# Boundary and slot order, row places and kept norms on GpSimd, value weighting in two halves, final stage with eight buffer sets and identity products

## The diff under test

- **TensorE, attention.** `vproj` goes ahead of `weighted` in turn 8, `x2T_` behind `tok` in turn 1.
- **VectorE, attention.** The first half of `values` is done in turn 8 of the step before instead of turn 0. `keep`, a copy of the norm's factors, goes to the end of GpSimd's `norm2`. `places` keeps only its two additions from PSUM; the rest of it (a product with the mask, three halving additions, a conversion) is the new function `place` on GpSimd, called in turn 0 of the next step, ahead of the scatter. `places` no longer waits for `routed_cols`.
- **ScalarE, attention.** In turn 3 `attn_out` stands first, and `probsT` goes behind `scaled` and `q_hi`.
- **Boundary.** `shifted_bias` goes behind all steps; the addition that uses it goes behind the table. In step 33 the two halves of image 30's scatter stand in turns 0 and 8 (they stood together in turn 7, ahead of the masks of image 31). The first two tiles' weight copies (`weights`) are made ahead of the tile loop, and ScalarE calls a gelu on a dummy column behind its last step.
- **Final stage.** Eight buffer sets, six images ahead. TensorE forms the sum of the two results as products with an identity (`sums`), and residual plus bias as a product with an identity that has a row of ones below it (`kept_rows`; the bias lies in row 98 of each residual buffer, put there by eight small transfers at the end of the experts). VectorE's `sum3` and `sum3y` become one addition from PSUM, GpSimd's `residual3` is gone, `output` reads PSUM. In `slots` the order on VectorE changes; on ScalarE it doesn't.

```diff
@@ norm2 (GpSimd)
+                pool.wait_ge(S["rstd2"], b + 1)
+                g_.tensor_tensor(kept[:, bass.ds(b, 1)].rearrange("p a n t -> p (a n) t"), nr2[:],
+                                 one3[:].unsqueeze(1).broadcast_to([R, 2, NT]), ALU.mult).then_inc(S["kept_norm"], 1)
@@ new on GpSimd
+            def place(j, par):
+                st = S["pos_steps"]
+                pool.wait_ge(S["pos"], j + 1)
+                g_.tensor_tensor(sl[:], mk[:], ps_[:].unsqueeze(1).broadcast_to([R, 2, NT, NE]), ALU.mult
+                                 ).then_inc(st, 1)
+                pool.wait_ge(st, 4 * j + 1)
+                for n, half in enumerate((4, 2, 1)):
+                    g_.tensor_tensor(sl[:, :, :, 0:half], sl[:, :, :, 0:half], sl[:, :, :, half:2 * half], ALU.add
+                                     ).then_inc(st, 1)
+                    pool.wait_ge(st, 4 * j + 2 + n)
...
+                g_.tensor_copy(slu[:, par], sl[:, :, :, 0]).then_inc(S["slots"], 1)
@@ step (GpSimd)
-                    if u == (0 if has["res"] else 7) and has["late"]:
+                    if u == 0 and has["late"]:
+                        place(i - 3, 1 - par)
+                    if u == 0 and has["late"]:
                         scatter(i - 3, 1 - par, 0)
-                    if u == (1 if has["res"] else 7) and has["late"]:
+                    if u == 1 and has["late"] and has["res"]:
                         scatter(i - 3, 1 - par, 1)
...
+                    if u == 8 and has["late"] and not has["res"]:
+                        scatter(i - 3, 1 - par, 1)
@@ step (ScalarE)
-                    if head:
+                    if u == 3 and has["res"]:
+                        attn_out(i - 1)
+                    if head and u != 3:
                         probsT(*head)
...
+                    if head and u == 3:
+                        probsT(*head)
@@ places (VectorE)
                 dve.wait_ge(S["rank_ps"], j + 1)
-                dve.wait_ge(S["routed_cols"], j + 1)
+                if not below(j, 1):
+                    dve.wait_ge(S["slots"], j)
+                    dve.wait_ge(S["pos_read"], j)
@@ step (VectorE)
+                    if u == 8 and has["emb"]:
+                        values(i + 1, 1 - par, 0)
                     if u == 0 and has["attn"] and has["res"]:
-                        for half in range(2):
-                            values(i, par, half)
+                        values(i, par, 1)
@@ final stage
-            slots(sp, B, [(2, load_image), (-2, store)])
+            slots(sp, B, [(6, load_image), (-2, store)], ring=UE)
-            slots(pool, B, [(0, norm3), (0, residual3)])
+            slots(pool, B, [(0, norm3)], ring=UE)
-            slots(act, B, [(0, normed3), (-1, scale3)])
+            slots(act, B, [(0, normed3), (-1, scale3)], ring=UE)
-            slots(dve, B, [(3, stats_back), (0, sum3), (-2, scale3), (0, sum3y), (-2, output), (0, stats3)])
+            slots(dve, B, [(3, stats_back), (-2, scale3), (0, sum3), (-2, output), (0, stats3)], ring=UE)
+            def sums(k, p):
+                pe.wait_ge(S[f"in{p}"], 6 * (k - p) + 48)
+                if not below(k, 4):
+                    pe.wait_ge(S["t3"], k - 3)
+                o = PS[0:R, p % 4, 0:w].rearrange("p (t d) -> p t d", t=NT)
+                for choice in range(2):
+                    last = mm(o, idn[0:R, 0:R], RES[p][:, :, choice, :], start=(choice == 0), stop=(choice == 1))
+                last.then_inc(S["sum_ps"], 1)
+            def kept_rows(k, p):
...
+                mm(PS[0:R, 4 + p % 4, 0:w].rearrange("p (t d) -> p t d", t=NT), sumb[:], H3b[p], start=True, stop=True
+                   ).then_inc(S["res_ps"], 1)
+            slots(pe, B, [(0, sums), (-1, kept_rows)], ring=UE)
```

More of the change, by code:

```diff
@@ L57 @@
 UP = 4
+UE = 8
 SMALL = {
@@ L204, in early_fusion_kernel @@
         adr = sb("adr", [1, 3, NE])
-        cmp_, cda = (stage[0:1, i, 0:TILES * NE].rearrange("p (n e) -> p n e", e=NE) for i in range(2))
+        cmp_, cda = (AT[0:1, 2 * i:2 * i + 2].rearrange("p h c n -> p (h c n)")[:, 0:TILES * NE].rearrange(
+            "p (n e) -> p n e", e=NE) for i in range(2))
         tio = sb("tio", [1, 2, TILES])
@@ L294, in steps, with slots @@
                 peeled(i)
-        def slots(eng, total, stages, by_expert=()):
+        def slots(eng, total, stages, by_expert=(), ring=UP):
             ahead = [a for a, _ in stages]
@@ L307, in peeled @@
                     if 0 <= s + a < total:
-                        stage_(s + a, (s + a) % UP, *([expert(s + a)] if stage_ in by_expert else []))
-            for s in range(-max(ahead), 2 * UP):
+                        stage_(s + a, (s + a) % ring, *([expert(s + a)] if stage_ in by_expert else []))
+            for s in range(-max(ahead), 2 * ring):
                 peeled(s)
@@ L325, in load_experts @@
                     eng.reg_load(regs, tab[0:1, 0, bass.ds(s + first, len(regs))])
-            load_experts(0, 2 * UP)
-            with eng.Fori(2 * UP, total - 2 * UP + 1, UP) as s:
-                for u in range(UP):
+            load_experts(0, 2 * ring)
+            with eng.Fori(2 * ring, total - 2 * ring + 1, ring) as s:
+                for u in range(ring):
                     if u == 0:
@@ L331, in slots @@
                     if u == 2:
-                        load_experts(0, s + UP)
+                        load_experts(0, s + ring)
                     for a, stage_ in stages:
-                        stage_(s + (u + a), (u + a) % UP,
+                        stage_(s + (u + a), (u + a) % ring,
                                *([halves[u // 2][2][u + a]] if stage_ in by_expert else []))
-            for s in range(total - UP, total - min(ahead)):
+            for s in range(total - ring, total - min(ahead)):
                 peeled(s)
@@ L395, in _ @@
             slots(sp, TILES, [(0, load_tile)])
+            sp.wait_ge(S["w_sb"], TILES)
+            for p in range(UE):
+                sp.dma_start(H3b[p][R:R + 1], outb[0:1].unsqueeze(1).broadcast_to([1, NT, D])
+                             ).then_inc(S["bias_row"], 16)
             for u in range(UP):
@@ L594, in _ @@
             steps(pool, step)
+            place(B - 1, 1)
             scatter(B - 1, 1, 0)
@@ L767, in step @@
                         x2_T(i - 2)
-                    if u == 3 and has["res"]:
-                        attn_out(i - 1)
                     if u == 5 and has["rout"]:
@@ L1108, in weights, with later_weights @@
                 v.tensor_copy(W1[:, u % 2], w1hl[:, :, bass.ds(e * FH, FH)]).then_inc(S["w_sb"], 1)
+            for first in range(2):
+                weights(first, first, dve.value_load(tab[0:1, 0, first:first + 1], min_val=0, max_val=NE - 1))
+            def later_weights(t, u, e):
+                if not below(t, 2):
+                    weights(t, u, e)
             def split(t, u):
@@ L1334, in step @@
                 for u in range(NU):
-                    if u == 4 and not has["attn"] and has["res"]:
-                        shifted_bias()
                     head = behind(i, u, 3, has)
@@ L1365, in step @@
                             qk(i + 1, u - 6, 1)
+                    if u == 1 and has["rout"]:
+                        x2T_(i - 2, par)
                     if u == 4 and has["res"]:
```

119 lines of the change are left out of this document (59 added, 60 removed).

## The computation

```python
h = tok(x, L0_tok_w, L0_tok_b)                 # (32, 196, 128)
h = concatenate([h, txt], axis=1)              # (32, 273, 128)
h = h + attn(layernorm(h), ...)
h = h + ffn(layernorm(h), ...)

# attn: 8 heads of 16; rope on q and k
logits = einsum('bhid,bhjd->bhij', q, k) * scale
logits = einsum('bhij,gh->bgij', logits, w_pre)    # heads mixed
attn = softmax(logits)
attn = einsum('bhij,gh->bgij', attn, w_post)       # mixed again
out = einsum('bhij,bhjd->bhid', attn, v) @ w_out.T + b_out

# ffn: 8 experts, two for each token
xn = layer_norm(x, ln_g, ln_b)
top_p, top_i = top_k(softmax(xn @ Wg), 2)
o = gelu(xn @ W1[e] + b1[e]) @ W2[e] + b2[e]
return layer_norm(x + sum of the two weighted o, out_g, out_b)
```

## Where the time went without the edit

| | |
|---|---|
| median of 3 runs | 1492.24 us (1491.61 to 1493.64) |
| the profiled execution | 1497.27 us, its span 1495.4 us |
| TensorE busy | 1242.3 us (83%) |
| ScalarE busy | 1021.6 us (68%) |
| VectorE busy | 949.0 us (63%) |
| GpSimd busy | 852.1 us (57%) |
| mean granted TensorE clock | 0.935 of 2.4 GHz |

### Profiler output for the unedited kernel

How to read it: one execution, slowest core, us unless ns; L and a number is a source line. 1 busy time by engine, 2 the same in 40 slices (tenths; PEclk the granted TensorE clock), 3 DMA queues, 4 the chain that set the end, 5 groups by cost and what they waited for, 6 DMA issues and landing times.

```text
span 1495.4 us, 34349 instructions
## 1 busy us (share of the span) xinstructions
PE 1242.3 (83%) x8194; PEld 1064.1 (71%) x8195; DVE 949.0 (63%) x3348; ACT 1021.6 (68%) x3007; POOL 852.1 (57%) x1653
## 2 busy tenths in 40 slices
PE   5899999999999999999999999998199999995000
PEld 4677777777777777777777777777099999994000
DVE  4776667767677676677666776663245454444887
ACT  2687878778777878787787877874055555553665
POOL 2135545555555655556555555553546666665998
PEclk9999999999999999999999999997589999998555
DMA  5001110101101011010111010100222222221554
GB/s 227 18 27 39 48 31 30 34 30 51 34 30 34 30 49 36 30 34 30 39 42 34 30 34 30 35 18 17 61 68 76 76 79 74 77 78 54 156 158 128
DMA packets 69455, 82.29 MB, mean 55 GB/s; under 512 B 11626, under 2 KB 59725, under 8 KB 68898
## 3 DMA queue, kind: packets, MB, share of 16 engines
q1 hardware_dynamic: 57216, 57.16, 13.2%
q0 software_dynamic: 11328, 19.07, 4.1%
q10 hardware_dynamic: 866, 5.55, 0.9%
HBM read 52.08 MB, written 30.65 MB: 55 GB/s over the span
## 4 chain that ended last, share of the span: by engine, by line
PE 41%; POOL 21%; issue 18%; DVE 12%; ACT 4%; POOLq 1%; DMA 1%; DVEq 1%; SPq 1%; ACTq 0%
PE PS L1411 9%; PE PS L1174 6%; PE PS L1258 5%; PE PS L1220 4%; PE PS L1398 3%; PE PS L1399 2%; PE PS L1400 2%; POOL rs L626 2%; DVE nmax L923 2%; POOL nr L507 2%; DVE VP L890 2%; POOL cf L525 2%; DVE bst L845 2%; POOL EK L495 2%; DVE sl L982 2%
## 5 line engine op out<-in xcount | busy, mean ns | idle before, releaser
L1220 PE MATMUL PS<-kT,qs 128*128 128x273 f32 x1024 | 280.1, 396 | 2.2 <-ACT E L668 1.8
L1258 PE MATMUL PS<-AT,VP 128*128 128x273 f32 x1024 | 278.4, 394 | 0.0
L923 DVE TENSOR_REDUCE nmax<-PS 128x2 f32<-128x546 f32 (+1 forms) x288 | 206.1, 715 | 73.1 <-PE PS L1220 73.1
L668 ACT ACTIVATE E<-PS,nmax 128x273 f32<-128x273 f32 x512 | 243.4, 483 | 11.8 <-DVE nmax L923 9.1
L556 POOL DMA_INDIRECT dram_routed<-xr,slu x192 | 189.5, 987 | 64.8 <-issue 64.8
L1220 PEld LDWEIGHTS PS<-kT,qs 128*128 128x128 f32 x1024 | 184.1, 190 | 36.1 <-issue 2.9
L607 POOL DMA_INDIRECT dram_results<-arena,du x152 | 166.3, 1094 | 64.2 <-issue 54.6
L695 ACT COPY AT<-PS 128x512 f32<-128x512 f32 x256 | 151.0, 590 | 67.8 <-PE PS L1238 65.5
L1258 PEld LDWEIGHTS PS<-AT,VP 128*128 128x128 f32 x1024 | 175.0, 191 | 20.4
L1238 PEld LDWEIGHTS PS<-small,E 128*128 128x128 f32 x1024 | 125.7, 140 | 46.8 <-ACT ATR L702 16.3
L1238 PE MATMUL PS<-small,E 128*128 128x128 f32 x1024 | 155.8, 274 | 3.0 <-ACT ATR L702 0.6
(11 more groups left out here) (187 smaller groups left out, 2745.5 us busy)
## 6 DMA issues: line engine op xcount, KB each, us to landing
arena<-in_x SPq DMA_DIRECT2D x32, 588.0 KB, 3.8
arena<-dram_routed SPq DMA_DIRECT2D x76, 144.0 KB
stage<-dram_results SPq DMA_DIRECT2D x32, 196.0 KB
dram_h<-H SPq DMA_DIRECT2D x32, 147.0 KB
w1hl<-dram_h SPq DMA_DIRECT2D x32, 147.0 KB
out<-w1hl SPq DMA_DIRECT2D x32, 98.0 KB
dram_routed<-xr,slu POOLq DMA_INDIRECT x192, 2.3
stage<-dram_results SPq DMA_DIRECT2D x32, 77.0 KB
```

The costliest lines, as they stand in the source:

```text
L668: nc.scalar.activation(bank, PS[0:rows, 2 * ((par + u) % 2) + t, 0:N], ACT.Exp, bias=nmax[0:rows, u, t:t + 1], accum_out=esum[0:rows, u, t ...
L923: v.tensor_reduce(nmax[0:rows, u], PS[0:rows, b0:b0 + 2, 0:N], AX.X, ALU.max, negate=True).then_inc(S["max"], 1)
L1220: last = mm(PS[0:rows, 2 * ((par + u) % 2) + t, 0:N], q, kT[:, par, 0:N], start=True, stop=True)
L1258: last = mm(acc, VP[:, par, g, c, :], AT[:, g, c, :], start=(g == 0 and c == 0), stop=False)
```

## A guess before measuring

A circle of waits through four engines bounds attention, a second one the final stage. Gains of 20 (attention), 11.8 (drained steps), 4.5 (boundary), 1.2 (expert start) and 10 (final stage) sum to 47.5: 1492.2 to 1445 us, range 1428 to 1467.

## Timing with the edit

Run time went down by 3.8%.

The changed kernel takes 1436.2 us (1434.82 to 1437.64), the kernel before beside it 1492.14 us; the ratio is 0.9624, 95% interval 0.9607 to 0.964. Forecast were 1445 us, between 1428 and 1467: the sign and the range were right, the gain was 55.9 us where 47.5 stood. The profiled execution has a span of 1435.3 us, against 1495.4 before; it lies 1.0 us above its median, the one before 5.1 above, so the table shows some 4 us more than the medians do.

The account below looks back on a forecast made before the run.

Parts of the forecast that it names:

- The ring: Attention: a dependence circle through four engines, 31.3 us a turn, sets the step; gain .7 us a step.
- `kept`: Attention, behind GpSimd's `norm2`: the small product lies on the circle of engines and costs .17 us a step.
- The turn-1 term: Attention, TensorE in turn 1: two waits, 1.03 us in the mean, go; less .2 for ScalarE, gain .83 a step.
- `place` on GpSimd: Attention: six operations, some 1.6 us, covered by GpSimd's 4.8 us wait before `norm1`; price in the loop nothing.
- The rival that makes GpSimd the bound: Attention: GpSimd replaces the removed wait, or ScalarE's turns 0 to 2 bound; 20 us fall away, 1465, chance .17.
- The attention output: Attention, turn 3: put first, it removes the 1.17 us wait before `proj`, but gains only .05 us a step.
- Drained steps: Last attention steps: without `shifted_bias` (12.32 us) ahead of `proj(31)`, gain 11.8 us, GpSimd's scatters being next late.
- Boundary and expert start: Between attention and experts: scatters and loads end earlier, gain 4.5 us; weight copies are ready, gain 1.2 us.
- Final stage: After the experts: two-image circle falls from 7.13 to 6.4 us, 3.2 an image; gain 10 us after clock loss.
- `residual3` gone gives nothing beyond that: Final stage: removing GpSimd's `residual3` adds nothing to the 11.5 us from the shorter two-image circle.
- Half clock: Final-stage rival: TensorE at half clock bounds, 3.87 us an image, 1466, chance .14; sign: .50 beyond first 10 us.

Follow-up runs that it names:

- the search: Against the changed kernel: logits copy and two-best-experts search moved ahead of the maximum of turn 3, 1414.69 us; search moved to turn 6 instead, 1456.43 us.
- the run with all three edits undone: Against the changed kernel: transpose ahead of the embedding, both halves of `values` in turn 0, `vproj` ending turn 8, row places on VectorE; 1469.75 us.

## Review

### Why the prediction was right, and where it was off

- **The ring** was read rightly. What comes off a piece of it comes off the step, on GpSimd (`kept`), on VectorE (the search) and on TensorE (turn 1); the largest visible wait, before `proj`, counts .04. The expected mark was not quite right: I looked for a wait of 1 us at `qk` or at the transposes of turn 8 in place of the one at `proj`. There is .44 (the weight load at `qk`) and .28 in the mean, and `proj` still waits .84, for the copy of the logits.
- **The turn-1 term is the one that was mis-sized**: .83 forecast, 1.25 in the trace, 1.23 by the run with all three edits undone. I took off only the two waits. With the embedding ahead of it, the transpose needs .26 us up to the scores (606.86 to 607.12), and the pair of them 1.57 where I had .42 + 1.36. And the .2 us that I charged for ScalarE's way from the copy of turn 0 to the rest-key transposes doesn't exist: they start at 609.43, .01 after `weighted` ends. In 29 steps these .4 us are 12, about the whole difference between forecast and trace (31.2 against 20).
- **`place` on GpSimd** costs nothing in the loop, as forecast. That VectorE is rid of it is the largest of the three parts of the turn-1 term; the prediction had counted it there without dividing. In the boundary it costs something: with the places on VectorE again, the stretch from the last `rr` to the first expert product is 31.45 us instead of 32.86.
- **`kept`**: .17 forecast, .15 in the trace, .17 by the run. The rival that makes GpSimd the bound is out. **The attention output**: .05 forecast, .04 in the length of the step, and in VectorE's piece, as said. The rule of the page GPSIMD Engine Reference of the Trainium skill (Engine selection), about twice VectorE's time with two inputs, would have given .4 (an estimate from that page and VectorE's own copy, .21 in the median before; the .20 that I doubled is a row of GpSimd). The trace doesn't agree for so small an operation: the row has .21.
- **Drained steps**: 11.8 forecast and 11.9 in the trace for the last step (17.66 us between the last two `rr`, before 29.52); next late are GpSimd's scatters, as said. Undoing the edit costs only 8.2 to 9.3, mostly because the products themselves vary with the clock they get (10.05 us there, 12.32 before).
- **Boundary and expert start**: 5.7 forecast, 5.9 in the trace. No run undoes these edits; how the gain divides among them is read from the traces and not shown.
- **Final stage**: 3.2 us an image forecast, 3.205 measured over the 31. The sum was right, partly by luck: GpSimd's first operation, which I had shortened by .22, is .07 longer, and the second, which I had left alone, is .35 shorter. One step was wrong: "`residual3` gone gives nothing beyond that" fell. With `residual3` on GpSimd and the sum of the results on TensorE the stage is as slow as before, because then VectorE waits for GpSimd instead of the reverse. Of the price I had taken the right amount (.7 us in a two-image ring), with the wrong engine paying it. The page SBUF — State Buffer of the Trainium skill (SBUF: two separate sides) says that whichever starts first gets the ports for its whole instruction. The trace agrees in both directions: .60 for GpSimd's small operation before, which starts .01 us after VectorE's addition at 1483.35, and 1.23 for VectorE's addition in the run with `residual3`, which starts .18 after GpSimd's.
- **Half clock**: the rival doesn't come, though its sign does. The first products run at .50, then the granted clock is 1.00; later it falls to .50 again for stretches (.67 from 1370 to 1380) and is .86 in the mean of the stage's last 80 us. Up to 1415 us the pace is the same at either level, 6.49 us for two images, and it is the same in the run with the attention output late, where the clock was 1.00 from 1350 to 1415. Some .9 us are lost at the start (forecast 1.3); that this is the clock's doing is not shown. It was nearer than the text made it: with two of the three products an image the granted clock was .50. At .50 throughout, the three products would take 3.9 us an image (the prediction's estimate); that was not run. Nor does any run take back the deeper loads, or the sum on TensorE alone.

### What to carry to other kernels

When engines wait for each other in a circle, follow one turn of it and cut it at three or four marks. A wait inside a piece that another engine covers is worth next to nothing, however large (.84 or 1.1 us before `proj`: .04 a step); a small operation on the path is worth nearly its length, on whichever engine (.21: .17), and one that can be moved to where its engine waits anyway the larger part of it (1.15: .70). When work is moved off such a path, move it ahead of the wait and not behind the run: behind it stands the next consumer.

### What was not expected of the hardware

- While 64 one-column products followed each other without a gap, TensorE's granted clock fell to the lower level: 4.00 us busy of 4.00, granted .98, then 3.00 of 3.00 at .50, behind an attention at 1.00 (the run with the bias in the drained step). In the changed kernel they start at .50 and stay there. The same 64 products took 10.05 and 13.79 us.
- With two 384-column products an image the granted clock was .50 (16.29 us busy of 20), with three it was 1.00 to .86 (53.72 of 80). What decides between them no run here shows.
- A VectorE conversion of 98x6 elements took 1.20 us beside a GpSimd addition of 128x294, .02 us after whose end it ended, and .18 without, so a small VectorE operation can be held as a large one is.
- The start of the kernel, up to the first `rr`, took between 76.2 and 80.6 us in kernels that differ little there; why was not examined.
